# Embedding sums with the embedding as the stationary operand

## The chip, the cores and the metric

The kernel runs on the 8 cores of one Trainium2 chip, each with 128 of the 1024 rows of the batch. Each core has five engines that run their own queues and meet at semaphores: TensorE (matmuls), VectorE, ScalarE, GpSimd and SyncE, whose queue issues the loads here. The metric is the device time of the slowest core in microseconds. In the profile PE is TensorE's matmuls, PEld its loads of stationary operands, DVE VectorE, ACT ScalarE, POOL GpSimd and SP SyncE.

## The reference

```
mask      = sequence_ids != 0                                  # (1024, 200)
seq_emb   = where(mask, item_embeddings[clip(ids - 1, 0)], 0)
pooled    = seq_emb.sum(1) / max(mask.sum(1), 1)               # (1024, 512)
user_rep  = pooled @ W_rec.T + b_rec
retrieved = item_embeddings[retrieved_indices].mean(1)         # 50 of 12,500 items
gate      = sigmoid(concat([user_rep, retrieved]) @ gate_W.T + gate_b)
fused     = gate * user_rep + (1 - gate) * retrieved
logits    = fused @ proj_W.T + proj_b                          # (1024, 12500)
```

All is fp32. `item_embeddings` and `proj_W` are 12,500 x 512, 25.6 MB each, and every core reads both.

## The kernel before

No row is gathered. The kernel counts how often each item occurs in each batch row and multiplies the counts by the whole embedding.

**Counts.** GpSimd writes ramps, VectorE and ScalarE turn ids into one-hot fp8 words, and TensorE multiplies these (L664) into tables of counts per item tile; ScalarE takes the tables out (L328, L336). A count word holds two bytes: how often the item is in the history, and how often in the retrieved list. Filler matmuls (`keep_busy`, L707) stand before, between and behind.

**Embedding stage.** The items come in 98 tiles of 128, two tiles to a unit, 49 units. A unit's 512 KB of embedding lie in `raw`. ScalarE rounds them to fp32r (`high`, L359), VectorE subtracts (`low`, L551), and the sum of two fp32r products stands for an fp32 one. The counts of a unit become fp32r in `weight`, [128 items, slot, tile, kind, 128 batch rows]: the history's by VectorE (L545), the retrieved by ScalarE (L351; for unit 0 by VectorE, L595). `high`, `low` and `weight` have 4 slots, freed when TensorE counts up `unit_used`. In `sum_part` (L670) the counts of one kind are the stationary operand and 512 columns of embedding stream: 2 tiles x 2 kinds x 2 parts, 8 matmuls a unit, 392 in all, into two PSUM banks, `hist_sum` and `retr_sum`, which hold [batch row, hidden]. For the last three units the history's sums come first and the retrieved ones after.

**User, gate.** The products that follow want the hidden dimension on the partitions. VectorE scales `hist_sum` by 1/length (L617), TensorE transposes it in 4 pieces (L748), ScalarE copies that to `pooled_t` (L434); the last unit's retrieved sums lie between. Then come the user product (L756), in its midst 4 transposes of the retrieved mean (L762), and the two halves of the gate product (L767 on `retr_t`, L773 on `user`). These are fp32, two passes of TensorE to a matmul.

**Projection.** For each of 25 blocks of 512 items (212 in the last), 4 pieces of the hidden dimension, three fp32r matmuls each (L790, L791, L794), into 8 PSUM banks; ScalarE takes the blocks out (L388) and stores them.

Each engine's queue is written out by hand in the order of the code and every wait is a semaphore. SyncE's queue loads the units in order, 16 ahead.

Of the kernel before, what the change touches and what calls it, by code (L numbers as in the profile page):

```python
# [5 lines left out]
ACT = mybir.ActivationFunctionType  # L6
# [47 lines left out]
WARM_UP, BETWEEN, KEEP_BUSY = 31, {0: 4, 1: 4, 2: 4}, 3  # L54
# [18 lines left out]
TAIL = 3  # L73
# [11 lines left out]
assert NBLK % QUARTERS == 1 and ROWS == P and TILE_IDS <= P and HI % 2 == 0 and TAIL < PARTS  # L85
# [3 lines left out]
EARLY = (2 * 2 * G * ONEHOTS * (LO_WORDS + HI_WORDS) + 2 * (LO_WORDS + SIDE * HI_WORDS + P + DUP * 2 * ROWS)  # L89
         + (2 * 4 + 5 * 2) * 2 * ROWS + 2 * HI * ROWS)  # L90
SPARE = EARLY - 4 * (EXTRA * 2 * HID + STAGE * 2 * NCOL + 2 * HID + 5 * KT * ROWS) - 2 * (BIAS_COLS + 3 * BIAS_N)
# [41 lines left out]
def build(nc, ids, emb, w_rec, b_rec, w_gate, b_gate, w_proj, b_proj, out):  # L133
    bias_dram = nc.dram_tensor("bias_dram", (3, BIAS_P * BIAS_N), BF16, kind="Internal").ap()
    with ExitStack() as ctx:
# [11 lines left out]
        ident = sb("ident", [P, P], F32)  # L147
        ones = sb("ones", [P, P], BF16)
        brec_sb = sb("brec_sb", [P, KT], F32)
# [9 lines left out]
        length = sb("length", [P, 1], F32)  # L159
        recip = sb("recip", [P, 1], F32)  # L160
# [3 lines left out]
        with ExitStack() as early:  # L164
            lo_word = sb("lo_word", [P, ONEHOTS, 2 * G, LO_WORDS], U16, early)
            hi_word = sb("hi_word", [P, ONEHOTS, 2 * G // SIDE, HI_WORDS, SIDE], U16, early)
            lo_ramp = sb("lo_ramp", [P, LO_WORDS], U16, early)
            hi_ramp = sb("hi_ramp", [P, HI_WORDS, SIDE], U16, early)
            column = sb("column", [P, P], U16, early)
            lo_runs = sb("lo_runs", [P, 2 * ROWS, DUP], U16, early)  # L170
            raw_ids = sb("raw_ids", [P, 2 * ROWS], I32, early)
            from_end = sb("from_end", [P, 2 * ROWS], F32, early)
            no_item = sb("no_item", [P, 2 * ROWS], BF16, early)
            mask = sb("mask", [P, 2, ROWS], BF16, early)
            item = sb("item", [P, 2 * ROWS], U16, early)
            lo_id = sb("lo_id", [P, 2 * ROWS], U16, early)
            hi_id = sb("hi_id", [P, 2 * ROWS], U16, early)
            counts = sb("counts", [P, HI, ROWS], U16, early)
        with ExitStack() as later:
            raw_extra = sb("raw_extra", [P, EXTRA, 2 * HID], F32, later)  # L180
            bias_row = sb("bias_row", [P, BIAS_COLS], BF16, later)
            bias_part = sb("bias_part", [P, 3, BIAS_N], BF16, later)
            stage = sb("stage", [P, STAGE, 2 * NCOL], F32, later)
            pooled = sb("pooled", [P, HID], F32, later)
            retr = sb("retr", [P, HID], F32, later)
# [14 lines left out]
        hist_sum, retr_sum = psum[:, 0, :], psum[:, 1, :]  # L200
        table = psum[:, 2:8, :].rearrange("p (s c) (d n) -> p s (c d) n", s=TABLE_SLOTS, d=TABLE_ROWS // 2)
        valid_count = psum[:, 2, 0:1]

        pooled_turn = psum[:, 2:4, 0:2 * P].rearrange("p h (k b) -> p h k b", k=2)
        retr_turn = psum[:, 4, :].rearrange("p (k b) -> p k b", k=KT)
        user_sum = [psum[:, bank, 0:ROWS] for bank in (5, 6, 7, 0)]
        gate_sum = [psum[:, bank, 0:ROWS] for bank in (1, 2, 3, 4)]
        logits = [psum[:, bank, 0:NCOL] for bank in (5, 6, 7, 0, 1, 2, 3, 4)]
# [50 lines left out]
        hist_done = sem("hist_done")  # L259
        pooled_ready = sem("pooled_ready")  # L260
        pooled_turned = sem("pooled_turned")
        pooled_t_ready = sem("pooled_t_ready")
        retr_ready = sem("retr_ready")
        retr_turned = sem("retr_turned")
# [40 lines left out]
        def _(pool):  # L305
# [7 lines left out]
            nc.gpsimd.iota(column[:, :], pattern=[[1, P]], base=0, channel_multiplier=0).then_inc(ramps_ready, 1)  # L313

        @block.scalar
        def _(act):
# [153 lines left out]
        def _(dve):  # L470
# [118 lines left out]
            for u in range(E_UNITS):  # L589
# [9 lines left out]
                if u == COUNT_AT:  # L599
                    count_ids()  # L600

                    dve.wait_ge(ramps_ready, 5)
                    nc.vector.tensor_tensor(ident[:, :], column[:, :], row_i[:, :].broadcast_to([P, P]),
                                            ALU.is_equal)
# [15 lines left out]
            dve.wait_ge(retr_t_ready, 1)  # L620
# [27 lines left out]
        def _(pe):  # L648
# [37 lines left out]

            def sum_retr(u):

                wait_retr_weight(u)
                sum_part(u, 1, high)  # L690
                sum_part(u, 1, low).then_inc(unit_used, 1)
# [13 lines left out]
            def keep_busy(times):  # L705
                for _ in range(times):
                    nc.tensor.matmul(hist_sum.rearrange("p (a b) -> p a b", b=P), ones[:, :],  # L707
# [8 lines left out]


            pe.wait_ge(table_taken, TABLES)
            for u in range(E_UNITS - TAIL):
                pe.wait_ge(high_ready, u + 1)  # L720
                pe.wait_ge(hist_weight_ready, u + 1)
                sum_part(u, 0, high)
                wait_retr_weight(u)
                sum_part(u, 1, high)
                pe.wait_ge(low_ready, u + 1)
                sum_part(u, 0, low)
                sum_part(u, 1, low).then_inc(unit_used, 1)
                if u == COUNT_AT + 2:
# [3 lines left out]
                    nc.tensor.matmul(valid_count, mask[0:TILE_HIST, 0, :], ones[0:TILE_HIST, 0:1], start=True, stop=False)  # L732
                    nc.tensor.matmul(valid_count, mask[0:TILE_HIST, 1, :], ones[0:TILE_HIST, 0:1], start=False, stop=True)\
                        .then_inc(count_ready, 1)
            for u in range(E_UNITS - TAIL, E_UNITS):
                pe.wait_ge(high_ready, u + 1)
                pe.wait_ge(hist_weight_ready, u + 1)
                sum_part(u, 0, high)
                pe.wait_ge(low_ready, u + 1)
                last = sum_part(u, 0, low)  # L740
            last.then_inc(hist_done, 1)
            for u in range(E_UNITS - TAIL, E_UNITS - 1):
                sum_retr(u)


            for k in range(KT):
                pe.wait_ge(pooled_ready, k // 2 + 1)
                last = nc.tensor.transpose(pooled_turn[:, k // 2, k % 2, :], pooled[:, k * P:(k + 1) * P], ident[:, :])  # L748
                if k % 2 == 1:
                    last.then_inc(pooled_turned, 1)  # L750
            sum_retr(E_UNITS - 1)
            pe.wait_ge(weights_loaded, 32)
            pe.wait_ge(pooled_t_ready, 2)
            for o in range(KT):
                for k in range(KT):
# [3 lines left out]
                if o == 0:  # L759
                    pe.wait_ge(retr_ready, 1)  # L760
                    for k in range(KT):
                        last = nc.tensor.transpose(retr_turn[:, k, :], retr[:, k * P:(k + 1) * P], ident[:, :])  # L762
                    last.then_inc(retr_turned, 1)
            pe.wait_ge(retr_t_ready, 1)
# [79 lines left out]
```

## Time and profile before

| what | us |
|---|---|
| median of 3 runs | 215.15 (215.09 to 216.35) |
| the profiled execution | 214.98 |
| its span (slowest core, core 4) | 213.2 |
| spans of the other cores | 211.3 to 213.2 |
| PE / PEld / DVE / ACT busy | 207.4 / 166.8 / 161.4 / 159.1 |
| L675, `high` and `low` parts, busy | 53.1 and 52.9 |

The rows below come from this one execution, core 4, times from the start of its span. Matmuls overlap in the profile, as one fills the array while the last drains: a matmul of 512 columns is shown as 389 ns, though the next starts 227 ns later. So what one costs is read from the starts, or from the chain of waits, which lays them end to end. PEclk is the share of 2.4 GHz that TensorE's clock was granted.

### The profile page before, as it was taken

How to read it: one execution, taken by the hardware profiler on the slowest of the kernel's cores; microseconds unless marked ns; L12 is line 12 of the kernel's file. 1: busy time of each engine (PE TensorE's matmuls, PEld its weight loads, DVE VectorE, ACT ScalarE, POOL GpSimd, SP SyncE). 2: the span in 40 equal slices, each digit the busy share in tenths (PEclk: the TensorE clock that was granted, in tenths of full speed). 3: DMA queues.
4: the chain of work that ended last, by engine and by line, in shares of the span. 5: the costliest groups of instructions: out<-in, count | busy, mean ns of one | idle time of the engine just before them, and what ended most of it. 6: DMA issues, size and time to landing. Idle time of an engine off the chain costs nothing.

```text
span 213.2 us, 3013 instructions; the slowest of 8 cores (211.3 to 213.2 us)
## 1 busy us (share of the span) xinstructions
PE 207.4 (97%) x1125; PEld 166.8 (78%) x1125; DVE 161.4 (76%) x211; ACT 159.1 (75%) x216; POOL 1.4 (1%) x9
## 2 busy tenths in 40 slices
PE   7988999999999999999999999999999999999995
PEld 2475878788888888888888998788787887878884
DVE  5999988988998777777775157768677686787860
ACT  3999989977777777777772564878688686877851
POOL 2000000000000000000000000000000000000000
PEclk9999999999999999999999988888888888889888
DMA  1999999999999999999999999999999999722223
GB/s 43 301 317 299 334 315 310 364 340 320 348 297 300 348 339 331 338 316 311 327 328 364 338 312 335 325 301 311 357 321 314 284 342 304 274 89 100 101 99 118
DMA packets 17207, 61.38 MB, mean 288 GB/s; under 512 B 2172, under 2 KB 2831, under 8 KB 16936
## 3 DMA queue, kind: packets, MB, share of 16 engines
q1 hardware_dynamic: 15006, 54.63, 80.0%
q10 hardware_dynamic: 2186, 6.55, 7.8%
q8 instruction: 9, 0.15, 0.3%
q14 instruction: 6, 0.05, 0.1%
HBM read 54.70 MB, written 6.48 MB: 287 GB/s over the span
## 4 chain that ended last, share of the span: by engine, by line
PE 87%; DVE 10%; DMA 1%; issue 0%; ACT 0%; DVEq 0%
PE psum L675 42%; PE psum L790 13%; PE psum L794 12%; PE psum L791 12%; DVE lo_word L521 4%; DVE hi_word L511 3%; PE psum L773 2%; DVE lo_word L537 2%; PE psum L767 2%; PE psum L756 2%; PE psum L664 2%; PE psum L702 1%; DMA raw_ids<-ids 1%; PE psum L707 0%; DVE hi_word L530 0%
## 5 line engine op out<-in xcount | busy, mean ns | idle before, releaser
L551 DVE TENSOR_TENSOR low<-raw,high 128x1024 fp32r<-128x1024 f32 x81 | 98.8, 1220 | 14.0 <-ACT high L359 13.8
L359 ACT ACTIVATE high<-raw 128x1024 fp32r<-128x1024 f32 x81 | 85.9, 1060 | 28.2 <-PE psum L675 17.4
L675 PE MATMUL psum<-high,weight 128*128 128x512 f32 x196 | 53.1, 390 | 0.1
L675 PE MATMUL psum<-low,weight 128*128 128x512 f32 x196 | 52.9, 389 | 0.0
L790 PE MATMUL psum<-high,weight 128*128 128x512 f32 (+1 forms) x100 | 43.2, 432 | 0.0
L675 PEld LDWEIGHTS psum<-high,weight 128*128 128x128 f32 x196 | 36.6, 188 | 8.0 <-ACT counts L328 0.6
L675 PEld LDWEIGHTS psum<-low,weight 128*128 128x128 f32 x196 | 36.8, 188 | 7.6
L794 PE MATMUL psum<-high,weight 128*128 128x512 f32 (+1 forms) x100 | 42.5, 425 | 0.0
L791 PE MATMUL psum<-low,weight 128*128 128x512 f32 (+1 forms) x100 | 42.5, 425 | 0.0
L790 PEld LDWEIGHTS psum<-high,weight 128*128 128x128 f32 x100 | 21.6, 216 | 5.8 <-issue 1.7
L551 DVE TENSOR_TENSOR low<-raw_extra,high 128x1024 fp32r<-128x1024 f32 (+1 forms) x18 | 20.7, 1154 | 6.5 <-ACT high L359 6.5
L794 PEld LDWEIGHTS psum<-high,weight 128*128 128x128 f32 x100 | 21.6, 216 | 4.2
L791 PEld LDWEIGHTS psum<-low,weight 128*128 128x128 f32 x100 | 21.7, 217 | 4.0
L545 DVE CAST weight<-counts 128x256 fp32r<-128x256 uint8 x49 | 14.2, 291 | 13.0 <-ACT high L359 12.6
L359 ACT ACTIVATE high<-raw_extra 128x1024 fp32r<-128x1024 f32 (+1 forms) x18 | 17.8, 1002 | 6.2 <-PE psum L794 5.6
L351 ACT ACTIVATE weight<-counts 128x256 fp32r<-128x256 uint8 x48 | 19.2, 401 | 0.0
L388 ACT ACTIVATE stage<-psum 128x512 f32<-128x512 f32 (+1 forms) x25 | 14.3, 570 | 3.0 <-PE psum L794 3.0
L664 PEld LDWEIGHTS psum<-hi_word,lo_word 125*128 125x128 fp8e5 x256 | 12.0, 97 | 4.3 <-DVE lo_word L537 4.0
L664 PE MATMUL psum<-hi_word,lo_word 125*128 125x98 fp8e5 x256 | 13.0, 207 | 1.9 <-DVE lo_word L537 1.4
L707 PE MATMUL psum<-ones 128*128 128x512 bf16 x46 | 12.9, 436 | 1.2 <-POOL ones L307 1.2
L328 ACT ACTIVATE counts<-psum 128x784 uint16<-128x784 f32 (+1 forms) x16 | 10.4, 742 | 0.9 <-PE psum L664 0.9
L345 ACT ACTIVATE hi_word<-hi_word,word_shift,word_factor 128x2352 uint16<-128x2352 uint16 (+1 forms) x5 | 10.5, 2103 | 0.4 <-DVE hi_word L511 0.4
(67 smaller groups left out, 83.6 us busy)
## 6 DMA issues: line engine op xcount, KB each, us to landing
raw<-emb SPq DMA_DIRECT2D x49, 512.0 KB, 14.8
raw<-w_proj SPq DMA_DIRECT2D x32, 512.0 KB, 19.0
raw_extra<-w_proj SPq DMA_DIRECT2D x16, 512.0 KB, 15.1
logits<-stage ACTq DMA_DIRECT2D x11, 512.0 KB, 8.2
wgate_sb<-w_gate SPq DMA_DIRECT2D x1, 2048.0 KB, 19.8
wrec_sb<-w_rec SPq DMA_DIRECT2D x1, 1024.0 KB, 21.8
logits<-stage ACTq DMA_DIRECT2D x2, 256.0 KB, 2.0
raw_extra<-w_proj SPq DMA_DIRECT2D x2, 212.0 KB, 19.1
```

The source lines that it names most:

```text
L345: nc.scalar.activation(words, words, ACT.Relu, scale=word_factor[:, :], bias=word_shift[:, :])\
L351: nc.scalar.activation(weight[:, u % PARTS, :, 1, :], count_bytes[:, 2 * u:2 * u + 2, 1, :], ACT.Copy).then_inc(retr_weight_ready, 1)
L359: nc.scalar.activation(high[:, u % PARTS, 0:width(u)], raw_of(u)[:, 0:width(u)], ACT.Copy).then_inc(high_ready, 1)
L388: nc.scalar.activation(stage[:, s, half * NCOL:half * NCOL + block_cols(n)], logits[n % 8][:, 0:block_cols(n)], ACT.Copy).then_inc(block_t ...
L545: nc.vector.tensor_copy(weight[:, u % PARTS, :, 0, :], count_bytes[:, 2 * u:2 * u + 2, 0, :])\
L551: nc.vector.tensor_tensor(low[:, u % PARTS, 0:width(u)], raw_of(u)[:, 0:width(u)], high[:, u % PARTS, 0:width(u)].bitcast(F32), ALU.subtract)\
L664: last = nc.tensor.matmul(table[:, i % TABLE_SLOTS, j, 0:HI], lo_bytes[0:TILE_IDS, g % ONEHOTS, half * SIDE + r, :], hi_bytes[0:TILE_IDS, ...
L675: last = nc.tensor.matmul(to, weight[:, u % PARTS, t, which, :], part[:, u % PARTS, t * HID:(t + 1) * HID], start=tile == 0 and part is hi ...
L707: nc.tensor.matmul(hist_sum.rearrange("p (a b) -> p a b", b=P), ones[:, :], ones[:, :].unsqueeze(1).broadcast_to([P, HID // P, P]), start= ...
L790: nc.tensor.matmul(to, mix_high[:, k, :], w_high, start=False, stop=False)
L791: nc.tensor.matmul(to, mix_high[:, k, :], w_low, start=False, stop=False)
L794: last = nc.tensor.matmul(to, mix_low[:, k, :], w_high, start=False, stop=k == KT - 1)
```

## The change

The operands of the sums change places. A 128 x 128 piece of the embedding (128 items, 128 of the hidden dimension) is stationary and the counts of both kinds, 256 columns that lie side by side in `weight`, stream. The result is [hidden, batch row], for each of 4 pieces of the hidden dimension the history's 128 columns and the retrieved list's 128, again in two PSUM banks (`sums`). As two pieces share a bank, both banks are first written with zeros by `begin_sums`, and no sum opens its own group. The 8 transposes, the identity and the buffers `pooled` and `retr` go. The length of each history is made for all partitions (128 columns) since it now divides along the columns. VectorE writes `pooled_t` and ScalarE `retr_t` from PSUM, each one bank at a time and in opposite order, and the user product runs over the first half of the hidden dimension for all four outputs before the second. The banks of the user and gate sums and the blocks are renumbered.

```diff
-WARM_UP, BETWEEN, KEEP_BUSY = 31, {0: 4, 1: 4, 2: 4}, 3
+WARM_UP, BETWEEN, KEEP_BUSY = 31, {0: 4, 1: 4, 2: 4}, 1
-        length = sb("length", [P, 1], F32)
-        recip = sb("recip", [P, 1], F32)
+        length = sb("length", [P, ROWS], F32)
+        recip = sb("recip", [P, ROWS], F32)
-        hist_sum, retr_sum = psum[:, 0, :], psum[:, 1, :]
+        sums = psum[:, 0:2, :].rearrange("p h (k w b) -> p (h k) w b", k=2, w=2)
...
@@ ScalarE
-            for half in range(2):
-                act.wait_ge(pooled_turned, half + 1)
-                nc.scalar.activation(pooled_t[:, 2 * half:2 * half + 2, :], pooled_turn[:, half, :, :],
-                                     ACT.Copy).then_inc(pooled_t_ready, 1)
             act.wait_ge(unit_used, E_UNITS)
-            nc.scalar.activation(retr[:, :], retr_sum, ACT.Copy, scale=1.0 / TOPK).then_inc(retr_ready, 1)
+            for half in (1, 0):
+                if half == 0:
+                    act.wait_ge(pooled_t_ready, 1)
+                chunks = slice(2 * half, 2 * half + 2)
+                nc.scalar.activation(retr_t[:, chunks, :], sums[:, chunks, 1, :], ACT.Copy,
+                                     scale=1.0 / TOPK).then_inc(retr_t_ready, 1)
...
-                if o == 1:
-                    act.wait_ge(retr_turned, 1)
-                    nc.scalar.activation(retr_t[:, :, :], retr_turn, ACT.Copy).then_inc(retr_t_ready, 1)
@@ VectorE
-            dve.wait_ge(hist_done, 1)
+            dve.wait_ge(unit_used, E_UNITS)
             dve.wait_ge(length_ready, 1)
-            for half in range(2):
-                cols = slice(half * HID // 2, (half + 1) * HID // 2)
-                nc.vector.tensor_scalar(pooled[:, cols], hist_sum[:, cols], recip[:, :], None, ALU.mult)\
-                    .then_inc(pooled_ready, 1)
+            for half in (0, 1):
+                if half == 1:
+                    dve.wait_ge(retr_t_ready, 1)
+                chunks = slice(2 * half, 2 * half + 2)
+                nc.vector.tensor_tensor(pooled_t[:, chunks, :], sums[:, chunks, 0, :],
+                                        recip[:, :].unsqueeze(1).broadcast_to([P, 2, ROWS]), ALU.mult)\
+                    .then_inc(pooled_t_ready, 1)
@@ TensorE
-            def sum_part(u, which, part):
-                to = (hist_sum, retr_sum)[which]
+            def sum_part(u, part):
                 for t in range(2):
                     tile = 2 * u + t
-                    last = nc.tensor.matmul(to, weight[:, u % PARTS, t, which, :],
-                                            part[:, u % PARTS, t * HID:(t + 1) * HID],
-                                            start=tile == 0 and part is high, stop=tile == HI - 1 and part is low)
+                    for k in range(KT):
+                        last = nc.tensor.matmul(sums[:, k, :, :], part[:, u % PARTS, t * HID + k * P:t * HID + (k + 1) * P],
+                                                weight[:, u % PARTS, t, :, :],
+                                                start=False, stop=tile == HI - 1 and part is low and k % 2 == 1)
                 return last
+            def begin_sums():
+                for half in range(2):
+                    nc.tensor.matmul(psum[:, half, :].rearrange("p (a b) -> p a b", b=P), ones[:, :],
+                                     zeros[:, :].unsqueeze(1).broadcast_to([P, HID // P, P]), start=True, stop=False)
...
-            for u in range(E_UNITS - TAIL):
+            for u in range(E_UNITS):
                 pe.wait_ge(high_ready, u + 1)
                 pe.wait_ge(hist_weight_ready, u + 1)
-                sum_part(u, 0, high)
                 wait_retr_weight(u)
-                sum_part(u, 1, high)
+                sum_part(u, high)
                 pe.wait_ge(low_ready, u + 1)
-                sum_part(u, 0, low)
-                sum_part(u, 1, low).then_inc(unit_used, 1)
+                sum_part(u, low).then_inc(unit_used, 1)
...
             pe.wait_ge(weights_loaded, 32)
-            pe.wait_ge(pooled_t_ready, 2)
-            for o in range(KT):
-                for k in range(KT):
-                    last = nc.tensor.matmul(user_sum[o], wrec_sb[:, k, o * P:(o + 1) * P], pooled_t[:, k, :],
-                                            start=k == 0, stop=k == KT - 1)
-                last.then_inc(user_done, 1)
+            for half in range(2):
+                pe.wait_ge(pooled_t_ready, half + 1)
+                for o in range(KT):
+                    for k in (2 * half, 2 * half + 1):
+                        last = nc.tensor.matmul(user_sum[o], wrec_sb[:, k, o * P:(o + 1) * P], pooled_t[:, k, :],
+                                                start=k == 0, stop=k == KT - 1)
+                    if half == 1:
+                        last.then_inc(user_done, 1)
+            pe.wait_ge(retr_t_ready, 2)
```

TensorE's queue, before, from the retrieved sums of the last unit but one to the gate product (`x` counts equal matmuls in a row):

```order
L675 MATMUL psum<-high,weight 128x512 x2
L675 MATMUL psum<-low,weight 128x512 x2
L748 MATMUL psum<-ident,pooled 128x128 x4
L675 MATMUL psum<-high,weight 128x512 x2
L675 MATMUL psum<-low,weight 128x512 x2
L756 MATMUL psum<-pooled_t,wrec_sb 128x128 x4
L762 MATMUL psum<-ident,retr 128x128 x4
L756 MATMUL psum<-pooled_t,wrec_sb 128x128 x12
L767 MATMUL psum<-retr_t,wgate_sb 128x128 x16
L773 MATMUL psum<-user,wgate_sb 128x128 x16
```

The same place in the changed kernel, whose line numbers are its own:

```order
L663 MATMUL psum<-weight,high 128x256 x8
L663 MATMUL psum<-weight,low 128x256 x8
L727 MATMUL psum<-pooled_t,wrec_sb 128x128 x16
L734 MATMUL psum<-retr_t,wgate_sb 128x128 x16
L740 MATMUL psum<-user,wgate_sb 128x128 x16
```

The last unit's 16 narrower matmuls stand right before the user product, with no transposes and no sums between. On VectorE, before, the last low part and the scaling, with their waits:

```order
L545 CAST weight<-counts 128x2x128 [waits high_ready]
L551 TENSOR_TENSOR low<-raw,high 128x1024 [waits high_ready]
L617 TENSOR_SCALAR pooled<-psum,recip 128x256 [waits length_ready,hist_done]
L617 TENSOR_SCALAR pooled<-psum,recip 128x256
```

And now:

```order
L534 CAST weight<-counts 128x2x128 [waits high_ready]
L540 TENSOR_TENSOR low<-raw,high 128x1024 [waits high_ready]
L604 TENSOR_TENSOR pooled_t<-psum,recip 128x256 [waits length_ready,unit_used]
L604 TENSOR_TENSOR pooled_t<-psum,recip 128x256 [waits retr_t_ready]
```

The scaling stays where it was in VectorE's queue, but waits for the last of all sums (`unit_used`) where it waited for the last of the history's (`hist_done`), and its second half for a copy of ScalarE.

## Rows read from the trace of the kernel before

**Rows 1.** The page: busy time by engine (us), and the chain by engine and line.
```profile
PE 207.4 (97%) x1125; PEld 166.8 (78%) x1125; DVE 161.4 (76%) x211; ACT 159.1 (75%) x216; POOL 1.4 (1%) x9
...
PE 87%; DVE 10%; DMA 1%; issue 0%; ACT 0%; DVEq 0%
PE psum L675 42%; PE psum L790 13%; PE psum L794 12%; PE psum L791 12%; DVE lo_word L521 4%; DVE hi_word L511 3%; PE psum L773 2%; DVE lo_word L537 2%; PE psum L767 2%; PE psum L756 2%; PE psum L664 2%; PE psum L702 1%; DMA raw_ids<-ids 1%; PE psum L707 0%; DVE hi_word L530 0%
```

**Rows 2.** Groups by line: busy us, mean ns of one, idle before and its releaser.
```profile
L551 DVE TENSOR_TENSOR low<-raw,high 128x1024 fp32r<-128x1024 f32 x81 | 98.8, 1220 | 14.0 <-ACT high L359 13.8
L359 ACT ACTIVATE high<-raw 128x1024 fp32r<-128x1024 f32 x81 | 85.9, 1060 | 28.2 <-PE psum L675 17.4
L675 PE MATMUL psum<-high,weight 128*128 128x512 f32 x196 | 53.1, 390 | 0.1
...
L707 PEld LDWEIGHTS psum<-ones 128*128 128x128 bf16 x46 | 4.8, 110 | 7.0 <-issue 2.9 <-POOL ones L307 1.2
```

**Rows 3.** Chain in order of time, 37 to 122 us: start, us, engine, line, count.
```profile
37.84 78.99 PE psum L675 x348
116.83 0.44 PE psum L748 x4
...
119.08 0.45 PE psum L762 x4
119.53 2.68 PE psum L756 x24
```

**Rows 4.** Timeline of weight loads, 5 to 13 us: start, us, row, count.
```profile
5.73 3.98 PEld L707 LDWEIGHTS psum<-ones 128*128 128x128 bf16 x19 [0.17 <-issue]
```

**Rows 5.** Timeline, end of the projection, two rows of 512 and two of 212 columns.
```profile
202.79 0.43 PE L791 MATMUL psum<-low,weight 128*128 128x512 f32 x1
...
208.56 0.43 PE L794 MATMUL psum<-high,weight 128*128 128x512 f32 x1
...
208.93 0.30 PE L791 MATMUL psum<-low,weight 128*128 128x212 f32 x1
...
210.27 0.30 PE L794 MATMUL psum<-high,weight 128*128 128x212 f32 x1
```

**Rows 6.** Timeline around the count matmuls, 36 to 38 us.
```profile
36.50 0.87 PEld L675 LDWEIGHTS psum<-low,weight 128*128 128x128 f32 x4
36.73 1.07 PE L675 MATMUL psum<-low,weight 128*128 128x512 f32 x4
...
37.63 0.10 PEld L732 LDWEIGHTS psum<-ones,mask 100*128 100x128 bf16 x1 [0.26 <-issue]
37.64 0.18 PE L732 MATMUL psum<-ones,mask 100*128 100x1 bf16 x1
```

**Rows 7.** Timeline, start of the embedding stage, 28 to 33 us.
```profile
28.03 0.29 DVE L545 CAST weight<-counts 128x256 fp32r<-128x256 uint8 x1 [0.16 <-ACT counts L328]
28.24 0.28 DVE L595 CAST weight<-counts 128x256 fp32r<-128x256 uint8 x1
...
28.44 0.76 PEld L675 LDWEIGHTS psum<-high,weight 128*128 128x128 f32 x4 [0.57 <-ACT counts L328]
...
29.00 0.40 ACT L351 ACTIVATE weight<-counts 128x256 fp32r<-128x256 uint8 x1
...
32.36 0.28 DVE L603 TENSOR_TENSOR ident<-column,row_i 128x128 f32<-128x128 uint16 x1
```

**Rows 8.** Timeline, end of the embedding stage, 115 to 119 us.
```profile
115.05 0.88 DVE L617 TENSOR_SCALAR pooled<-psum,recip 128x256 f32<-128x256 f32 x2 [1.95 <-PE psum L675]
...
117.56 0.62 PE L675 MATMUL psum<-low,weight 128*128 128x512 f32 x2
...
118.22 0.60 ACT L437 ACTIVATE retr<-psum 128x512 f32<-128x512 f32 x1 [0.47 <-PE psum L675]
```

**Rows 9.** Busy us and counts by stretch, then PEclk, DMA share, GB/s.
```profile
90.00:110.00 20.00, 20.00 (x90) 16.57 (x89) 15.75 (x23) 15.08 (x23) 0.00 (x0) 1.00 1.00 324
...
125.00:137.00 12.00, 12.00 (x68) 10.36 (x67) 7.93 (x17) 6.48 (x13) 0.00 (x0) 0.81 1.01 332
```

More of the change, by code:

```diff
@@ L71 @@
 RAW, EXTRA, PARTS = 16, 8, 4
-TAIL = 3
 COUNT_AT = 2
@@ L84 @@
 STORES = [sum(i % STAGE == s for i in list(range(NBLK // 2)) + [NBLK // 2 - 1, NBLK // 2]) for s in range(STAGE)]
-assert NBLK % QUARTERS == 1 and ROWS == P and TILE_IDS <= P and HI % 2 == 0 and TAIL < PARTS
+assert NBLK % QUARTERS == 1 and ROWS == P and TILE_IDS <= P and HI % 2 == 0
 assert SEQ < RETR_WEIGHT and TOPK < RETR_WEIGHT
 assert 4 * EXTRA * 2 * HID + 2 * (BIAS_COLS + 3 * BIAS_N) <= 2 * G * ONEHOTS * 2 * (LO_WORDS + HI_WORDS)
-EARLY = (2 * 2 * G * ONEHOTS * (LO_WORDS + HI_WORDS) + 2 * (LO_WORDS + SIDE * HI_WORDS + P + DUP * 2 * ROWS)
+EARLY = (2 * 2 * G * ONEHOTS * (LO_WORDS + HI_WORDS) + 2 * (LO_WORDS + SIDE * HI_WORDS + DUP * 2 * ROWS)
          + (2 * 4 + 5 * 2) * 2 * ROWS + 2 * HI * ROWS)
-SPARE = EARLY - 4 * (EXTRA * 2 * HID + STAGE * 2 * NCOL + 2 * HID + 5 * KT * ROWS) - 2 * (BIAS_COLS + 3 * BIAS_N)
+SPARE = EARLY - 4 * (EXTRA * 2 * HID + STAGE * 2 * NCOL + 5 * KT * ROWS) - 2 * (BIAS_COLS + 3 * BIAS_N)
 def group_tables(g):
@@ L146, in build @@
         weight = sb("weight", [P, PARTS, 2, 2, ROWS], F32R)
-        ident = sb("ident", [P, P], F32)
         ones = sb("ones", [P, P], BF16)
+        zeros = sb("zeros", [P, P], BF16)
         brec_sb = sb("brec_sb", [P, KT], F32)
@@ L168, in build @@
             hi_ramp = sb("hi_ramp", [P, HI_WORDS, SIDE], U16, early)
-            column = sb("column", [P, P], U16, early)
             lo_runs = sb("lo_runs", [P, 2 * ROWS, DUP], U16, early)
@@ L183, in build @@
             stage = sb("stage", [P, STAGE, 2 * NCOL], F32, later)
-            pooled = sb("pooled", [P, HID], F32, later)
-            retr = sb("retr", [P, HID], F32, later)
             pooled_t = sb("pooled_t", [P, KT, ROWS], F32, later)
@@ L199, in build @@
         psum = ctx.enter_context(nc.psum_tensor("psum", [P, 8, 512], F32))
-        hist_sum, retr_sum = psum[:, 0, :], psum[:, 1, :]
+        sums = psum[:, 0:2, :].rearrange("p h (k w b) -> p (h k) w b", k=2, w=2)
         table = psum[:, 2:8, :].rearrange("p (s c) (d n) -> p s (c d) n", s=TABLE_SLOTS, d=TABLE_ROWS // 2)
[L202 to L208, printed above, removed]
+        valid_count = psum[:, 2, 0:ROWS]
+        user_sum = [psum[:, bank, 0:ROWS] for bank in (5, 6, 7, 4)]
+        gate_sum = [psum[:, bank, 0:ROWS] for bank in (1, 2, 3, 0)]
+        logits = [psum[:, bank, 0:NCOL] for bank in (5, 6, 7, 4, 1, 2, 3, 0)]
         def raw_of(u):
@@ L312, in _ @@
                 .then_inc(ramps_ready, 1)
-            nc.gpsimd.iota(column[:, :], pattern=[[1, P]], base=0, channel_multiplier=0).then_inc(ramps_ready, 1)
+            nc.gpsimd.memset(zeros[:, :], 0.0).then_inc(ramps_ready, 1)
         @block.scalar
@@ L600, in _ @@
                     count_ids()
-                    dve.wait_ge(ramps_ready, 5)
-                    nc.vector.tensor_tensor(ident[:, :], column[:, :], row_i[:, :].broadcast_to([P, P]),
-                                            ALU.is_equal)
                 if u == COUNT_AT + 4:
@@ L610, in _ @@
                     split_bias()
[L613 removed]
+            dve.wait_ge(unit_used, E_UNITS)
             dve.wait_ge(length_ready, 1)
[L615 to L618 removed]
+            for half in (0, 1):
[5 more added lines that the diff above has]
+                    .then_inc(pooled_t_ready, 1)
             split_low(E_UNITS)
[L620 removed]
+            dve.wait_ge(retr_t_ready, 2)
             for o in range(KT):
@@ L706, in keep_busy @@
                 for _ in range(times):
-                    nc.tensor.matmul(hist_sum.rearrange("p (a b) -> p a b", b=P), ones[:, :],
+                    nc.tensor.matmul(psum[:, 0, :].rearrange("p (a b) -> p a b", b=P), ones[:, :],
                                      ones[:, :].unsqueeze(1).broadcast_to([P, HID // P, P]), start=True, stop=True)
@@ L715, in _ @@
             keep_busy(KEEP_BUSY)
+            pe.wait_ge(ramps_ready, 5)
+            begin_sums()
             pe.wait_ge(table_taken, TABLES)
-            for u in range(E_UNITS - TAIL):
+            for u in range(E_UNITS):
                 pe.wait_ge(high_ready, u + 1)
                 pe.wait_ge(hist_weight_ready, u + 1)
-                sum_part(u, 0, high)
                 wait_retr_weight(u)
-                sum_part(u, 1, high)
+                sum_part(u, high)
                 pe.wait_ge(low_ready, u + 1)
-                sum_part(u, 0, low)
-                sum_part(u, 1, low).then_inc(unit_used, 1)
+                sum_part(u, low).then_inc(unit_used, 1)
                 if u == COUNT_AT + 2:
@@ L731, in _ @@
                     pe.wait_ge(rest_taken, TABLE_SLOTS)
-                    nc.tensor.matmul(valid_count, mask[0:TILE_HIST, 0, :], ones[0:TILE_HIST, 0:1], start=True, stop=False)
-                    nc.tensor.matmul(valid_count, mask[0:TILE_HIST, 1, :], ones[0:TILE_HIST, 0:1], start=False, stop=True)\
+                    nc.tensor.matmul(valid_count, ones[0:TILE_HIST, :], mask[0:TILE_HIST, 0, :], start=True, stop=False)
+                    nc.tensor.matmul(valid_count, ones[0:TILE_HIST, :], mask[0:TILE_HIST, 1, :], start=False, stop=True)\
@@ L734, in _ @@
                         .then_inc(count_ready, 1)
[L735 to L743, printed above, removed]
-            for k in range(KT):
[L747 to L750, printed above, removed]
@@ L751, in _ @@
-            sum_retr(E_UNITS - 1)
-            pe.wait_ge(weights_loaded, 32)
-            pe.wait_ge(pooled_t_ready, 2)
-            for o in range(KT):
-                for k in range(KT):
-                    last = nc.tensor.matmul(user_sum[o], wrec_sb[:, k, o * P:(o + 1) * P], pooled_t[:, k, :],
-                                            start=k == 0, stop=k == KT - 1)
-                last.then_inc(user_done, 1)
[L759 to L763, printed above, removed]
```

8 lines of the change are left out of this document (removed).

## The prediction

> **What bounds the kernel now.** I read the page's busy shares first, then the chain of waits, then the timeline around the three places that the edit touches. TensorE is busy 97% of the 213.2 us span and has 87% of the chain, and the embedding line alone, L675, has 42% [rows 1]. DMA is busy too, but it is not what TensorE waits for: idle time before L675's matmuls is 0.1 us in all [rows 2]. From 28.5 us on the chain is TensorE back to back: its longest row has 348 matmuls of L675 in 78.99 us, so 0.2270 us each, and behind it come the transposes, the user and gate products, the projection [rows 3]. ScalarE and VectorE have slack beside it: for each unit (8 of these matmuls, 1.816 us) ScalarE works 1.06 + 0.40 = 1.46 us and VectorE 1.22 + 0.29 = 1.51 us [rows 2, 7]. So what counts is what the edit does to TensorE's stream, in the embedding stage (28.5 to 118.0 us) and at its end.
>
> **The change, part by part.**
>
> *The stream.* 392 matmuls of 512 moving columns become 784 of 256. The columns are the same (200,704); the weight loads double. Before, one costs 0.2270 us, so the stage's matmuls cost 392 x 0.2270 = 89.0 us. Bare streaming at the full clock would be 512 / 2.4 GHz = 0.2133 us, and the bf16 filler matmuls of the same width come close: 18 steps between 19 loads in 3.98 - 0.11 us, 0.215 each [rows 2, 4]. So an fp32r matmul carries an extra 0.012 to 0.014 us at this clock. What that extra is decides the result:
> - If it is a rate (fp32r columns are delivered a little slower), 256 columns cost half: 0.1135 us, and the stage is unchanged, 784 x 0.1135 = 89.0 us.
> - If it is paid once per matmul, 256 columns cost 0.1067 + 0.0137 = 0.1203 us, and the stage costs 94.3 us, 5.3 more.
>
> The trace leans to the rate. In the projection the granted clock is 0.81 and 512 columns take 0.262 us (22 steps from 202.79 to 208.56) [rows 5], which is 512 / 1.95 GHz (0.81 of 2.4) = 0.2626 with nothing added: a cost of issuing or of swapping weights would show there too, while a limit on delivery hides behind a slower array. It is also no quarrel with the weight load running beside it: the last matmul before the count (the fourth of the row at 36.73 us, so started near 37.41) ran without one, the weight row being idle from 37.37 to 37.63, and the next matmul still came 0.23 later [rows 6]. And the fp32 products of the user stage, also with a load of 128 fp32 columns each, stand 2.68 / 24 = 0.1117 us apart [rows 3]: swapping fp32 weights costs at most 0.005 over their 0.1067. Against it: a start-up of the moving read that only shows at full delivery rate would fit all of these as well. I take the rate, 0.1135.
>
> *The floor of the weight load.* Each matmul still loads 128 fp32 columns, now every 0.11 us instead of every 0.23. The nearest rows that are as short: fp32 passes at 0.1117, transposes at 0.44 / 4 = 0.110 [rows 3], and the last block's 212-column fp32r matmuls at 0.81: 208.93 to 210.27 in ten steps, 0.134 each, where streaming alone would be 0.109 [rows 5]. There the load sets the pace, 128 columns at half of 1.95 GHz being 0.131. At full clock the same load is 0.107 to 0.112, just under 0.1135. So at the full clock the load hides by a hair; at 0.81 it would be 0.134 against a stream of 0.131.
>
> The Trainium skill (TensorE: Matmul & The Clock Gate, LDWEIGHTS) puts a load at its columns over 1.2 GHz, so 0.107 us for 128, whatever the rows: by it the load would hide under 256 columns too, with no slack, and the sum is as above. The 0.134 at 0.81 shows that the load slows with the array's clock, so the rows decide where the page's figure would not.
>
> *The start.* The first matmul now also waits for the retrieval weights of unit 0: the cast at L595 ends at 28.24 + 0.28 = 28.52, the one it waited for before at 28.32, and the first load came 0.12 after that [rows 7]. +0.20 us. Later units' retrieval weights come by ScalarE long before their turn: unit 1's end near 29.40, its first matmul is due near 30.4 [rows 7]. Three filler matmuls become one filler and two that write zeros, all 512 columns of bf16: nothing. The two count matmuls grow from 1 to 128 columns: 2 x 0.05 = +0.1. On VectorE the length and its reciprocal grow from 1 to 128 elements, while the identity's comparison, also 128 x 128, goes (0.28, the nearest row for either [rows 7]). A reciprocal of that width stands in no row; between 0.28 and 1 us it lies in VectorE's spare 0.3 us of each unit, and if that ran out its low part, and so TensorE, would be late once by the rest. I take nothing.
>
> *The end of the stage.* Removed from TensorE: 8 transposes, 0.44 + 0.45 = -0.89 us [rows 3]; from ScalarE and VectorE copies that lay beside TensorE. Added: a wait with nothing to cover it, since the three last retrieval sums that hid VectorE's scaling are gone. From the last matmul's stream end: its results need another 0.17 (the row of two L675 matmuls starting 117.56 lasts 0.62, its second starts at 117.79, ends at 118.18, and ScalarE follows 0.04 later [rows 8]); VectorE scales half of the sums, 128 x 256 from PSUM, 0.48 at most: two such of L617, partly overlapping, take 0.88 [rows 8]; then 0.12 from VectorE's end to a weight load [rows 7] and 0.11 for the load. 0.17 + 0.04 + 0.48 + 0.12 + 0.11 = +0.92. The second half is scaled under the first half's 16 passes (16 x 0.1117 = 1.79), and ScalarE's two copies also, half as wide as the 0.60 of L437 [rows 8]. Sum of this part: +0.03.
>
> *The projection* is untouched: same instructions, same clock, its weights prefetched.
>
> Sum: 0.0 + 0.2 + 0.1 + 0.03 = +0.3 us. The profiled execution took 214.98 us (1.8 around its span of 213.2), the median is 215.15. Sum 215.3 on the one, 215.5 on the other. I say **215.5**, between 215 and 217.3 in this case, as the load has no slack and a few matmuls may slip.
>
> **The rivals.**
>
> *A fixed cost per matmul.* 0.0137 each, 784 instead of 392: +5.3 + 0.3, so 220.8 at the median; slower. Place: every matmul of the stage. It shows as slower once two 256-column matmuls stand over 0.1159 apart (0.0024 more than forecast, 1.9 us over 784, brings 215.5 to 217.4). For it: the start-up reading above. Against: the rows at 0.81 and the fp32 passes. 28%.
>
> *The extra belongs to wide matmuls.* Then the pace is the load's, 0.1117 or even the transposes' 0.110: 784 x 0.1117 = 87.6, -1.4 + 0.3: 214.0; with 0.110, 86.2, -2.8 + 0.3: 212.7. No row of fp32r at the full clock under 512 columns speaks against it, none for it. 12%, a third of it under 213.
> The Trainium skill (TensorE: Matmul & The Clock Gate, Back-to-back issue gap) has N / 2.4 + 2.5 ns for every type, which is this rival: 0.1092 us at 256 columns. The bf16 filler agrees with it at 0.215, fp32r at 0.227 does not.
>
> *The clock falls in the embedding stage.* It was granted in full in each of the four stretches from 34 to 110 us, and 0.81 in the one from 125 us [rows 9], when dense data first stood on both sides of the array; before, the stationary side held counts, mostly zeros. Now the embedding is loaded twice as often and the counts stream. If the fall came at 28 us: 784 x 0.134 = 105.1, +16.1 + 0.3: 231.5. Against it: the products are as sparse as before, and fewer columns of dense data move. 6%.
> The Trainium skill (same page, the peak-current limiter under the clock gate) says that a die's clock goes to 13/16 under dense all-core matmuls and that this depends on the data; that speaks for the low chance, and no row here shows this pairing of operands.
>
> *Load and stream not overlapping* (0.11 + 0.11) is excluded by the 212-column rows at 0.134. That the change doesn't remove what it says can't be: the transposes are not in its instructions.
>
> **How the numbers follow.** Forecast 51%, fixed cost 28%, wide-only 12%, clock 6%, unforeseen slips 3%. The range drops the clock, the deeper half of wide-only and the slips: 213.6 to 221.0. A measurement tells about 1% (213.0 to 217.3) from no change. Faster: 4% of wide-only and 2% besides, 6%. Same: the forecast and the rest of wide-only, 59%. Slower: fixed cost, clock, slips, 35%.
>
> **What would show it.** In the profile after: the chain's row of the embedding line divided by its count, 0.1135 against 0.120, 0.111 or 0.134; the granted clock in 34 to 110 us, 1.00; a wait of VectorE for the last matmul and TensorE idle near 0.9 us before the user product, whose chain row is then 32 passes in one piece; the first matmul near 28.7 us. The forecast is wrong if the first of these is.

## Result and profile after

The changed kernel takes 220.21 us (median of 10 runs, 220.06 to 220.43) against 215.15, a ratio of 1.023 with a 95% interval of 1.021 to 1.025: 5.06 us slower. That is near the first rival's time (220.8), not the forecast's (215.5, no change); it lies inside the stated range only because the range was drawn to take this rival in. The profiled execution's span is 218.3 us against 213.2.

From the page after, busy time by engine, the chain's shares and three groups by line (busy us, mean ns of one, idle before):

```profile
PE 211.6 (97%) x1509; PEld 186.6 (85%) x1509; DVE 162.3 (74%) x210; ACT 158.2 (72%) x214; POOL 1.4 (1%) x9
...
PE 87%; DVE 10%; DMA 1%; issue 0%; ACT 0%; DVEq 0%
...
L663 PE MATMUL psum<-weight,high 128*128 128x256 f32 x392 | 55.2, 283 | 0.3 <-DVE weight L584 0.3
L663 PE MATMUL psum<-weight,low 128*128 128x256 f32 x392 | 55.0, 283 | 0.0
L663 PEld LDWEIGHTS psum<-weight,high 128*128 128x128 f32 x392 | 50.5, 192 | 0.8 <-ACT counts L318 0.8
```

L663 is the line that was L675 [rows 1, 2]. Nothing new bounds the kernel: TensorE still has 87% of the chain and no idle time before these matmuls but 0.3 us at the start. Busy weight loads went from 166.8 to 186.6 us, which looks like the cause and, as the runs below show, is not what sets the pace. The chain of waits, in order of time (start, us, what), gives the pace:

```profile
28.56 9.82 PE psum L663 x80
38.51 84.54 PE psum L663 x704
123.07 0.43 DVE pooled_t L604
123.64 3.81 PE psum L727 x32
127.44 3.71 PE psum L734 x32
131.16 4.27 PE psum L740 x32
```

The two halves of the gate product before:

```profile
122.21 3.86 PE psum L767 x32
126.07 4.27 PE psum L773 x32
```

704 matmuls in 84.54 us are 0.1201 us each, where two of 256 columns should have cost one of 0.2270 [rows 3]. The stage's matmuls take 9.82 + 84.54 = 94.36 us; before they took 9.32 + 78.99 + 0.92 = 89.23 (the 9.32 is the 40 matmuls ahead of the first row of [rows 3], 28.47 to 37.79 us). So the stage costs 5.13 us more, and the rest of the chain nearly cancels:

- The eight transposes are gone, -0.89.
- In their place the chain has VectorE's 0.43 and 0.16 of handing over, and the user product's 32 passes take 3.81, where back to back they took 0.89 + 2.68 = 3.57 [rows 3]: +0.83.
- The first matmul comes 0.09 later (28.56 against 28.47), and the two count matmuls take 0.13 (38.38 to 38.51) instead of 0.05 (37.79 to 37.84).
- The first half of the gate product takes 3.71 instead of 3.86, -0.15, as less of it ran at a clock of 0.81; at the full clock it takes 3.57 (experiment 4).

The end of the stage in the timeline (start, us, row, [idle before and what ended it]):

```profile
121.91 1.12 PE L663 MATMUL psum<-weight,low 128*128 128x256 f32 x8
123.07 0.84 ACT L428 ACTIVATE retr_t<-psum 128x256 f32<-128x256 f32 x2 [4.63 <-PE psum L663]
123.07 0.84 DVE L604 TENSOR_TENSOR pooled_t<-psum,recip 128x256 f32<-128x256 f32 x2 [5.09 <-PE psum L663]
...
123.64 3.81 PE L727 MATMUL psum<-pooled_t,wrec_sb 128*128 128x128 f32 x32 [0.61 <-DVE pooled_t L604]
```

The last of the eight starts at 121.91 + 7 x 0.12 = 122.75, so its stream ends near 122.87. VectorE begins 0.20 us after that, and the first user product another 0.57 later. From the windows, 90 to 110 us, with the columns of [rows 9]:

```profile
90.00:110.00 20.00, 20.00 (x169) 20.00 (x168) 14.99 (x21) 13.86 (x21) 0.00 (x0) 1.00 1.01 319
```

The other stretches from 34 to 122 us also have 1.00. The clock was granted in full in the stage, so the clock rival did not happen.

A reading aid for what follows: the chips of the experiments grant the clock differently from the one above, so a kernel's microseconds are compared with the kernel before on the same chip alone, or with cores whose clock stayed full.

### The profile page after: what moved, and what is told of

Its sections match the earlier page's. It is cut to its first block, busy times and chain, and to the rows that moved or that the text cites. A ratio compares the mean times of both kernels' runs of the same rounds, so it can differ in the third digit from the quotient of the medians.

```text
span 218.3 us, 3779 instructions; the slowest of 8 cores (216.4 to 218.3 us)
## 1 busy us (share of the span) xinstructions
PE 211.6 (97%) x1509; PEld 186.6 (85%) x1509; DVE 162.3 (74%) x210; ACT 158.2 (72%) x214; POOL 1.4 (1%) x9
## 4 chain that ended last, share of the span: by engine, by line
PE 87%; DVE 10%; DMA 1%; issue 0%; ACT 0%; DVEq 0%
PE psum L663 43%; PE psum L757 12%; PE psum L758 12%; PE psum L761 12%; DVE lo_word L510 4%; DVE hi_word L500 3%; PE psum L740 2%; DVE lo_word L526 2%; PE psum L727 2%; PE psum L734 2%; PE psum L652 2%; PE psum L690 1%; DMA raw_ids<-ids 1%; DVE hi_word L519 0%; DVE item L479 0%
## 5 line engine op out<-in xcount | busy, mean ns | idle before, releaser
L663 PE MATMUL psum<-weight,high 128*128 128x256 f32 x392 | 55.2, 283 | 0.3 <-DVE weight L584 0.3
L663 PE MATMUL psum<-weight,low 128*128 128x256 f32 x392 | 55.0, 283 | 0.0
L663 PEld LDWEIGHTS psum<-weight,high 128*128 128x128 f32 x392 | 50.5, 192 | 0.8 <-ACT counts L318 0.8
L663 PEld LDWEIGHTS psum<-weight,low 128*128 128x128 f32 x392 | 50.6, 192 | 0.0
L757 PEld LDWEIGHTS psum<-high,weight 128*128 128x128 f32 x100 | 21.6, 216 | 5.7 <-issue 1.7
L761 PEld LDWEIGHTS psum<-high,weight 128*128 128x128 f32 x100 | 21.7, 217 | 4.2
L758 PEld LDWEIGHTS psum<-low,weight 128*128 128x128 f32 x100 | 21.7, 217 | 4.0
L318 ACT ACTIVATE counts<-psum 128x784 uint16<-128x784 f32 (+1 forms) x16 | 10.4, 743 | 0.9 <-PE psum L652 0.9
```

The lines of the kernel that those rows point to most:

```text
L663: last = nc.tensor.matmul(sums[:, k, :, :], part[:, u % PARTS, t * HID + k * P:t * HID + (k + 1) * P], weight[:, u % PARTS, t, :, :], star ...
L757: nc.tensor.matmul(to, mix_high[:, k, :], w_high, start=False, stop=False)
L758: nc.tensor.matmul(to, mix_high[:, k, :], w_low, start=False, stop=False)
L761: last = nc.tensor.matmul(to, mix_low[:, k, :], w_high, start=False, stop=k == KT - 1)
```

## Experiments

**1. The old operands at the new width.** The kernel before, with each matmul of the stage in two halves.

```diff
-                    last = nc.tensor.matmul(to, weight[:, u % PARTS, t, which, :],
-                                            part[:, u % PARTS, t * HID:(t + 1) * HID], ...)
+                    for h in range(2):
+                        cols = slice(h * HID // 2, (h + 1) * HID // 2)
+                        last = nc.tensor.matmul(to[:, cols], weight[:, u % PARTS, t, which, :],
+                                                part[:, u % PARTS, t * HID + h * HID // 2:t * HID + (h + 1) * HID // 2],
+                                                ...)
```

> The kernel before, only that each 512-column matmul of the embedding stage is two of 256 columns with the same stationary counts; transposes and order as before. Three theories of the 0.120 us between two matmuls of the changed kernel: (A) each fp32r matmul costs its columns at 2.4 GHz plus a fixed 0.0133 us; (B) 0.120 is the pace of loading 128 fp32r columns, and the stream hides under it; (C) it comes with the swapped operands (dense embedding stationary, sparse counts moving). A and B: 784 x 0.120, 5.2 us more than before, 220.3. C: 0.1135 apart, no change, 215.2.

Measured: 209.55 us, the kernel before on this chip 204.34 (full clock to the end), ratio 1.025 (1.023 to 1.027), +5.21. From its chain:

```profile
28.46 9.83 PE psum L677 x80
38.34 83.62 PE psum L677 x696
```

83.62 / 696 = 0.1201: the same pace with sparse counts stationary and dense embedding moving. C falls. The loss belongs to the width; whatever else the change does adds up to nearly nothing (it costs 5.06 us in all, the width alone 5.21).

**2. Widths by themselves.** The changed kernel with 16 matmuls of each of several shapes put behind the embedding stage, operands from the last unit.

```diff
+            for stationary, moving in PROBE:
+                for i in range(16):
+                    nc.tensor.matmul(psum[0:stationary, 5 + i % 2, 0:moving], high[:, 0, 0:stationary],
+                                     tiles[:, 0:moving], start=True, stop=True)
...
```

Three groups of bf16 ones follow, with 512, 256 and 128 moving.

> The changed kernel, with 12 groups of 16 matmuls put between the embedding stage and the user product, into banks that are free there: fp32r with 128 stationary columns and 512, 384, 256, 192, 128 moving; with 64 stationary and 512, 256, 128 moving; with 32 stationary and 256 moving; bf16 with 512, 256, 128 moving. Spacing by A, in ns: 226.7, 173.3, 120, load pace below that (not over 112); and with 64 or 32 stationary columns again 226.7 and 120, and 67 for 128 moving. By B: 226.7 (not explained), 160 to 170, 120, 120, 120; and with 64 or 32 stationary columns under 113 for 256 moving. bf16: 215, 108 to 110, 56 by both. The granted clock should stay 1.00, otherwise the group is read at its own clock. Total 20 us more by the sum of the groups.

Measured in one execution, clock at 1.00, from the groups by line and shape; with 16 in a row, (busy - mean of one) / 15 is the spacing, to about 0.004:

```profile
L726 PE MATMUL psum<-weight,high 128*128 128x384 f32 x16 | 3.0, 336 | 0.0
...
L726 PE MATMUL psum<-weight,high 128*128 128x256 f32 x16 | 2.1, 282 | 0.0
L726 PE MATMUL psum<-weight,high 128*32 128x256 f32 x16 | 2.0, 280 | 0.0
L726 PE MATMUL psum<-weight,high 128*64 128x256 f32 x16 | 2.0, 276 | 0.0
L726 PE MATMUL psum<-weight,high 128*128 128x192 f32 x16 | 1.9, 273 | 0.0
L726 PE MATMUL psum<-weight,high 128*128 128x128 f32 x16 | 1.9, 273 | 0.0
L730 PE MATMUL psum<-ones 128*128 128x256 bf16 x16 | 1.9, 272 | 0.0
...
L726 PE MATMUL psum<-weight,high 128*64 128x128 f32 x16 | 1.1, 222 | 0.0
```

384 columns: (3.0 - 0.336) / 15 = 0.178; the starts, once settled, are 0.1733 apart. 192 and 128 cost alike, 0.112 between settled starts: a floor, and it is lower than the 0.120 of 256. B falls, since a load that took 0.120 would hold these at 0.120 as well. That the floor is the load's is seen with 64 stationary columns: 128 moving then stand 0.060 apart, (1.1 - 0.222) / 15 = 0.059 by the row. bf16 with 256 columns stands at 0.109.

A was not right in all of it. With 64 stationary columns the settled starts are 0.231 (512 moving) and 0.113 (256) apart, and with 32 and 256 moving 0.118, where A says 0.2267, 0.120 and 0.120; for 64 with 128 moving it says 0.067, not 0.060. The twelve groups took 26 us (122.97 to 149.32) where 20 were expected.

**3. More widths, each on its own line.** The same edit with 12 other groups.

> As the first probe, other widths, each group of 16 on its own line: 128 stationary columns with 512, 448, 320, 288, 256, 240, 224 moving, then 96 with 512 and 256, 64 with 384 and 256, 32 with 512. The first probe gave 226.7, 173.3, 120.0 and then a floor of 111.7 ns for 128 stationary columns, so (A) columns at 2.4 GHz plus 13.3 ns: 226.7, 200.0, 146.7, 133.3, 120.0, 113.3, and 111.7 at 224, the floor. But 64 stationary columns gave 113.3 with 256 moving and some 231 with 512, which is neither A (120, 226.7) nor a load that costs less. If the extra falls with the loaded columns: 96 gives 223.3 and 116.7. If it is a matter of how the load's end falls against the stream's, 96, 64 and 32 give no such order, between 5 and 20 ns over their columns.

The timeline, one row for each group of 16; the difference of two starts over 16 is the spacing:

```profile
122.91 3.82 PE L724 MATMUL psum<-weight,high 128*128 128x512 f32 x16
126.56 3.40 PE L726 MATMUL psum<-weight,high 128*128 128x448 f32 x16
129.80 2.51 PE L728 MATMUL psum<-weight,high 128*128 128x320 f32 x16
132.15 2.27 PE L730 MATMUL psum<-weight,high 128*128 128x288 f32 x16
134.26 2.08 PE L732 MATMUL psum<-weight,high 128*128 128x256 f32 x16
136.17 1.96 PE L734 MATMUL psum<-weight,high 128*128 128x240 f32 x16
137.97 1.94 PE L736 MATMUL psum<-weight,high 128*128 128x224 f32 x16
139.75 3.84 PE L738 MATMUL psum<-weight,high 128*96 128x512 f32 x16
143.43 2.02 PE L740 MATMUL psum<-weight,high 128*96 128x256 f32 x16
145.29 2.94 PE L742 MATMUL psum<-weight,high 128*64 128x384 f32 x16
148.07 2.00 PE L744 MATMUL psum<-weight,high 128*64 128x256 f32 x16
149.90 3.87 PE L746 MATMUL psum<-weight,high 128*32 128x512 f32 x16
```

| fp32r, full clock, ns | spacing | columns / 2.4 GHz | over it |
|---|---|---|---|
| 128 stationary, 512 moving | 228 (227 once settled) | 213.3 | 15 (13) |
| 448 | 202.5 | 186.7 | 16 |
| 320 | 147 | 133.3 | 14 |
| 288 | 132 | 120.0 | 12 |
| 256 | 119.5 | 106.7 | 13 |
| 240 | 112.5 | 100.0 | 12 (at the floor) |
| 224 | 111 | 93.3 | 18 (floor) |
| 96 stationary, 512 and 256 | 230, 116 | 213.3, 106.7 | 17, 9 |
| 64 stationary, 384 and 256 | 174, 114.5 | 160.0, 106.7 | 14, 8 |

For 128 stationary columns the extra does not shrink with the width, 12 to 16 ns from 512 down to 256: so it is paid per matmul, as A says, until the load's floor of 111 to 112 takes over at some 240 columns. With fewer stationary columns A is not exact (8 or 9 ns at 256, 17 at 512), nor is an extra in proportion to the loaded columns, which would give 223 for 96 with 512 and not 230. What the extra consists of stays open. Each matmul here loads a stationary operand of its own, so a price per matmul and a price per load are not told apart.

**4. The uncovered wait.** The changed kernel, the last unit summed bank by bank, so that VectorE may start on the first bank 8 matmuls early.

```diff
+                    pe.wait_ge(low_ready, u + 1)
+                    sum_part(u, high, (0, 1))
+                    sum_part(u, low, (0, 1)).then_inc(hist_done, 1)
+                    sum_part(u, high, (2, 3))
+                    sum_part(u, low, (2, 3)).then_inc(unit_used, 1)
...
-            dve.wait_ge(unit_used, E_UNITS)
+            dve.wait_ge(hist_done, 1)
```

> The changed kernel, only that the last unit's 16 matmuls first finish the pieces of the first PSUM bank (8), then those of the second (8), and VectorE starts to scale the first half as soon as the first bank is done. If the uncovered wait before the user product (0.85 us by the trace) is a cost of its own on the path, it goes: 8 matmuls x 0.120 = 0.96 us cover it, 219.4 against 220.2. If the first product waits for something else there, no change.

Measured: 219.97 us, but the kernel before took 204.34 on this chip, as its clock stayed full and this one's fell from the gate product on. So it was run again beside the changed kernel:

> The changed kernel itself, to stand beside the next run on one chip. If the clock is granted as in its first runs 1.023 of the kernel before (5.1 us); with the full clock to the end 209.4.

> The changed kernel with the last unit's sums finished bank by bank, again, now beside the changed kernel on one chip. In its trace the wait before the user product is gone already, so 0.6 to 0.9 us less than the changed kernel where both have the same clock; if another wait had taken its place, nothing.

Measured: 220.58 us for the changed kernel, 219.74 for the other: -0.84. On the cores that kept the full clock in both profiled executions, spans 207.4 and 206.6: the same 0.8. From the chain of core 5 of each, first the changed kernel, then the other:

```profile
38.59 84.54 PE psum L663 x704
123.15 0.43 DVE pooled_t L604
123.72 3.81 PE psum L727 x32
```

```profile
38.59 84.53 PE psum L664 x704
123.12 3.57 PE psum L735 x32
```

VectorE has left the chain. The wait was real and on the path: the 0.83 us of the chain, nearly the 0.89 of transposes whose place it had taken. The kernel before stood at 204.31 here with the clock full (its spans near 202.1): on like cores the reordered change is still 4.5 us behind.

**5. The projection in halves.** The kernel before, with each projection matmul in two halves.

```diff
+                    for h in halves:
+                        nc.tensor.matmul(to[:, h], mix_high[:, k, :], w_high[:, h], start=False, stop=False)
```

(and the other two products likewise)

> The kernel before, only that each matmul of the projection is two of half its width (256, and 106 in the last block), where the granted clock is 0.81. By A the fixed 0.0133 us adds to the stream at any clock: 0.1313 + 0.0133 = 0.1446 each, 288 x 2 x 0.0133 = 7.7 us more less nothing, 222.9. If it hides behind a slower array, as the 0.262 us of 512 columns say, the pace is the larger of stream 0.1313 and weight load 0.134: 576 x 0.0027 = 1.6 us more, and 0.3 in the last block: 217.0.

> The projection in halves again, since the chip of its first run granted the full clock all through: there 4.6 us more, by A 288 x 0.0133 = 3.8 and 12 x 0.112 = 1.3 in the last block. At 0.81 the extra should hide: 1.6 + 1.6 in the last block, where each half is at the load's 0.134, so 3.2 us more; by an extra at any clock 9.

Measured: 208.92 against 204.34, 1.023 (1.021 to 1.025), then 208.82 against 204.31, 1.022 (1.020 to 1.024); +4.6 and +4.5, at the full clock, where A says 288 x 0.0133 + 1.3 = 5.1, half a microsecond more than measured. Both profiled executions kept the full clock, so their traces say nothing on 0.81. One other execution of the second run did not keep it: its cores 2 and 3 have spans of 217.2 against 206.8 with a mean granted clock of 0.915. An estimate from these, as no trace of it was kept: (1 - 0.915) / (1 - 0.81), so 0.45 of the span or 98 us, was at 0.81; if a half takes 0.1333 there instead of 0.120, these cost 10 us, and if it takes 0.1446, 17. The 10.4 measured fit the first. Its timeline (rows of two halves 0.24 apart, so 0.120 each, now with dense operands on both sides):

```profile
149.93 0.40 PE L798 MATMUL psum<-high,weight 128*128 128x256 f32 x2
150.17 0.40 PE L792 MATMUL psum<-high,weight 128*128 128x256 f32 x2
150.41 0.40 PE L794 MATMUL psum<-low,weight 128*128 128x256 f32 x2
```

**6. A pause of ones ahead of the dense products.** The changed kernel with 16, then 48 bf16 filler matmuls behind the embedding stage. It was meant for the granted clock (last section).

```diff
+            for i in range(16):
+                nc.tensor.matmul(psum[:, 5, :].rearrange("p (a b) -> p a b", b=P), ones[:, :],
+                                 ones[:, :].unsqueeze(1).broadcast_to([P, HID // P, P]), start=True, stop=True)
```

> The changed kernel with 16 bf16 filler matmuls of ones (3.4 us) between the embedding stage and the user product. On the two chips of the earlier runs the granted clock of the projection fell to 0.81 on some cores in every execution of the changed kernel, in 4 of 18 of the kernel before. If that is set by what the array did just before the dense products, a pause of ones makes it rarer: 209.4 + 3.4 - 0.6 = 212.2 where it stays full. If it follows from the projection alone, or from the whole embedding stage, nothing changes: 223 to 224.

> The same with 48 fillers, 10.3 us. If the pause matters by its length: full clock oftener than with 16, 219.1. If not: 230 to 231.

Measured on a third chip: 218.6 and 225.14 us against 210.19, ratios 1.039 (1.036 to 1.041) and 1.071 (1.068 to 1.073), so +8.4 and +15.0. The change's 5.1 and 3.4 or 10.3 of filler, less the 0.8 of the wait that the filler covers, make 7.7 and 14.6; the 0.7 and 0.4 left over have no explanation here. On this chip the clock falls for a part of the projection in the kernel before as well (mean granted clock 0.95 to 0.97), so neither expectation could be put to the test, and the question is open. But one execution of the first had the clock down within the embedding stage of core 2. Three other cores of it took over 1000 us for a reason not known, so it is used for this pace only; chain and window of core 2:

```profile
54.91 75.16 PE psum L663 x564
```

```profile
60.00:80.00 20.00, 20.00 (x152) 20.00 (x151) 0.81 1.00 325
```

75.16 / 564 = 0.1333 us at 0.81: the load's floor that the last block's 212 columns had shown [rows 5], and at which the second half of the gate product runs (4.27 / 32 = 0.1334), 0.002 over a stream of 0.1313. The extra of 0.0133 is not added here.

## The prediction, point by point

- **What bounds the kernel** (TensorE, by its stream): held.
- **The stream**: this step failed. The prediction put two readings of the 0.0137 us that an fp32r matmul costs over its columns, a rate or a price per matmul, and took the rate. Measured 0.1201 instead of 0.1135, 784 x 0.0066 = 5.2 us (5.13 by the chain); the other reading's 0.1203 came within 0.0002. The measured time is 4.7 us over the forecast, as the small terms came out 0.4 lower together. Of the arguments for the rate, the one from 0.81 is where it went wrong: there 512 columns cost nothing extra, and 256 cost no more than the load's floor, but at the full clock the extra is a price per matmul all the same. An extra that hides behind a slower array needn't be a rate. The fp32 products, 0.1117 apart, bound the load's floor and said nothing on an fp32r stream. That the extra needs no load beside it was read from one matmul [rows 6]: the load of the matmul behind it began only at 37.63, so that matmul may have waited for its own load, and the row does not show the extra. It would have been compatible with both readings anyway.
- **The floor of the weight load**: held, 0.111 to 0.112 at full clock (224, 192, 128 columns) and 0.1333 at 0.81. An estimate by the Trainium skill (TensorE: Matmul & The Clock Gate, LDWEIGHTS), 128 columns over 1.2 GHz, so 0.107, lies 0.004 to 0.005 under the measured floor at the full clock.
- **The start**, +0.20: counted from VectorE's first cast, the first matmul begins 0.64 us later where it began 0.44 later (27.92 to 28.56 after, 28.03 to 28.47 before [rows 7]), so +0.20. Held; as that cast came 0.11 earlier on the core of the profile after, only +0.09 of it stands in the chain. The count matmuls: +0.1 forecast, +0.08 measured. The reciprocal took 0.95 us on VectorE, and no matmul of the stage waited for it, as forecast.
- **The end of the stage**: -0.89 and +0.92 forecast, -0.89 and +0.83 measured. Held, and experiment 4 shows that the wait was paid in full.
- **The projection untouched**: it held, 215.67 - 135.43 = 80.24 us from its first bias matmul to ScalarE's last copy in the chain, against 80.28 before.
- **The rivals.** The price per matmul is what happened; 28% was too little for it, as the rows did not tell it from the rate. "Wide only" falls with 256 columns at 0.120, 0.008 over the floor, and 384 at 0.1733. An estimate by the Trainium skill (TensorE: Matmul & The Clock Gate, Back-to-back issue gap) is 0.1092 for 256 columns: bf16 takes that here (0.109), fp32r does not. The clock did not fall in the embedding stage of the result's profile. Load and stream do overlap.

## What to carry to other kernels

Read what a matmul costs over its columns from two widths, not from one: a single width can't tell a rate from a price per matmul, and halving the width pays the price twice. For fp32r at the full clock here that is 0.013 us, so splitting 512 columns into 256 costs 6% and puts the stream within 0.008 us of the floor of its own weight load. And a removed step that ran back to back on the bounding engine saves only its own time, 0.89 us here, and a wait with no cover behind the last sum takes back nearly all of it, 0.83; finishing the last sums in the order in which they are consumed covers it (-0.84 us).

## What the runs showed of the hardware

The extra of an fp32r matmul over its columns at 2.4 GHz is 12 to 16 ns for 128 stationary columns from 256 to 512 moving, with the dense operand on either side or on both. At 0.81 it is gone: 512 columns take 0.262 us, their bare stream [rows 5], and 256 take 0.1333, the load's floor. For 96, 64 and 32 stationary columns and 256 to 512 moving it is between 7 and 18 and follows no rule found here. The load's floor for 128 fp32r columns is 0.111 to 0.112 us at the full clock and 0.1333 at 0.81.

Which operand is stationary may matter to the clock that is granted afterwards. On the two chips of experiments 1 to 5 some cores ran partly at 0.81 in all 8 executions of the changed kernel and all 15 of the reordered one, in 4 of 18 of the kernel before, 2 of 5 with counts stationary at 256 columns, 1 of 8 with the projection in halves, and in none of the two probes, one execution each, which have 26 and 31 us of further matmuls between the stage and the dense products. In the kept traces of these chips the fall begins in the second half of the gate product: on core 0 of the changed kernel its row in the chain is

```profile
131.11 4.13 PE psum L740 x32
```

where core 5, at the full clock, takes 3.57, and the projection behind it stays at 0.81. All these kernels share both parts. This is why the changed kernel's median is 220.58 on a chip where the kernel before has 204.31: of these 16.3 us the clock makes 11.2 (spans of 218.6 and 207.4 in one execution) and the change itself, on like cores, 5.3 (207.4 against 202.1). The pause of experiment 6 ran on a third chip and did not decide it; the cause is open.
